# One-hots of a count matrix beside a gather: made in the middle of a round, or at the end of the round before

## The diff under test

`mid(r)` keeps slab add 0 and the one-hots of sub 2. A new `build_round(h, r)`, called behind the side work of round r, does the slab adds of round r's remaining subs and then makes the one-hots of the first two subs of round r + 1 (`begin`, which also holds the waits and the clearing at a slab's start). A new `with_build` joins it to the side work of both hops. So VectorE's order around a round is now: edge one-hots of round r + 1; slab add 0; one-hots of sub 2; AS add; side work; slab adds 1 and 2; one-hots of subs 0 and 1 of round r + 1. TensorE's, GpSimd's and SP's streams are as before, and so are the number and shape of all instructions.

```diff
--- before.py
+++ after.py
@@ -1557,30 +1557,44 @@
                 nc.vector.tensor_tensor(part, part, build_bank(s)[:, 0:CELLS].rearrange("p (t n) -> p t n", n=SUBW),
                                         ALU.add).then_inc(slab_added, 1)
 
+            def begin(s):
+
+                if s % SLAB_SUBS == 0:
+                    b = s // SLAB_SUBS
+                    if b == SLABS // 2:
+                        dve.wait_ge(table_written[1], 16 * TABLE_DMAS[1])
+                    if b:
+                        dve.wait_ge(slab_stored, 16 * b)
+                    nc.vector.memset(NN[:, 0:5100], 0.0).then_inc(cell_zero, 1)
+                    dve.wait_ge(cell_zero, b + 1)
+                cells_of(s)
+
             def building(h):
+
 
                 def mid(r):
                     subs = subs_of(h, r)
-                    for i, s in enumerate(subs):
-                        if s % SLAB_SUBS == 0:
-                            b = s // SLAB_SUBS
-                            if b == SLABS // 2:
-                                dve.wait_ge(table_written[1], 16 * TABLE_DMAS[1])
-                            if b:
-                                dve.wait_ge(slab_stored, 16 * b)
-                            nc.vector.memset(NN[:, 0:5100], 0.0).then_inc(cell_zero, 1)
-                            dve.wait_ge(cell_zero, b + 1)
-                        if i >= 2:
-                            add_cells(subs[i - 2])
-                        cells_of(s)
-                    for s in subs[-2:]:
+                    for s in subs[0:1]:
                         add_cells(s)
+                    for s in subs[2:]:
+                        begin(s)
                 return mid
+
+            def build_round(h, r):
+
+
+                for s in subs_of(h, r)[1:]:
+                    add_cells(s)
+                for s in subs_of(h, r + 1)[0:2]:
+                    begin(s)
+
+            def with_build(h, side):
+                return {r: lambda r=r: [side.get(r, lambda: None)(), build_round(h, r)] for r in range(ROUNDS)}
 
             beside_hop1[0] = lambda: [spread_subs(), cell_numbers()]
             first_kv = beside_hop1[1]
             beside_hop1[1] = lambda: [first_kv(), choose_path()]
-            add_pass(dve, st, 1, beside_hop1, mid=building(1))
+            add_pass(dve, st, 1, with_build(1, beside_hop1), mid=building(1))
             for s in range(GROUPS):
                 close_hop(s)
             for s in range(GROUPS):
@@ -1596,7 +1610,7 @@
                 dve.wait_ge(pv_free, V.n)
 
             head_products_out()
-            add_pass(dve, st, 2, {2 * t + 2: lambda t=t: accumulate(X, [t]) for t in range(T)}, mid=building(2))
+            add_pass(dve, st, 2, with_build(2, {2 * t + 2: lambda t=t: accumulate(X, [t]) for t in range(T)}), mid=building(2))
             dve.wait_ge(slab_stored, 16 * SLABS)
 
             def softmax(v, part, stat):
```

## The computation

```
xn = layernorm(x)
x = x + gcn(xn) + linear_attention(xn)                # gcn: two hops, edge weights
x = x + mixture_of_experts(layernorm(x))
xn = layernorm(x)
x = x + gin(xn) + linear_attention(xn)                # gin: sums over edges, weight 1, two times
x = x + routed_experts(x)

gcn:  h = x;  twice:  h = 0.5 * segment_sum(norm * h[src], dst) + 0.5 * x
gin:  h = (1 + eps) * h + segment_sum(h[src], dst)
```

## Baseline

| | us |
|---|---|
| median of 3 runs | 3194.84 |
| lowest, highest | 3193.8, 3196.0 |
| the profiled execution | 3192.5 |
| its span in the trace | 3190.7 |
| TensorE busy | 2532.3 (79%) |
| VectorE busy | 1402.2 (44%) |
| GpSimd busy | 1238.1 (39%) |
| ScalarE busy | 441.7 (14%) |

### One profiled run, no edit

How to read it: one execution, slowest core, us unless ns; L and a number is a source line. 1 busy time by engine, 2 the same in 40 slices (tenths; PEclk the granted TensorE clock), 3 DMA queues, 4 the chain that set the end, 5 groups by cost and what they waited for, 6 DMA issues and landing times.

```text
span 3190.7 us, 38780 instructions
## 1 busy us (share of the span) xinstructions
PE 2532.3 (79%) x13192; PEld 1919.3 (60%) x13192; DVE 1402.2 (44%) x3940; ACT 441.7 (14%) x938; POOL 1238.1 (39%) x1303
## 2 busy tenths in 40 slices
PE   4657777776666666689779998978888889999999
PEld 2445555565655555568545565577777766666666
DVE  7776767665765755533632212122222221331122
ACT  0200111111000000132421104300000001223322
POOL 0075767764777777110010000077777740000000
PEclk9977888887878878779889999999999999989999
DMA  2132443443344344010212210277777740000001
GB/s 98 41 91 77 135 127 102 132 127 109 104 137 137 104 136 137 26 33 1 75 48 71 73 47 27 83 206 209 210 209 209 209 124 1 20 11 10 10 11 41
DMA packets 104861, 299.71 MB, mean 94 GB/s; under 512 B 22173, under 2 KB 39573, under 8 KB 103305
## 3 DMA queue, kind: packets, MB, share of 16 engines
q0 software_dynamic: 74080, 220.55, 23.9%
q1 hardware_dynamic: 30633, 77.27, 7.3%
HBM read 257.26 MB, written 40.47 MB: 93 GB/s over the span
## 4 chain that ended last, share of the span: by engine, by line
PE 59%; DVE 15%; DMA 13%; issue 6%; POOL 3%; ACT 2%; DVEq 2%; POOLq 0%; SPq 0%; ACTq 0%
PE ps L1033 15%; PE ps L508 13%; DMA NN<-table,src_i 7%; PE ps L1005 7%; DMA rows<-table,src_i 6%; DVE onehot L606 4%; PE ps L1102 4%; PE ps L803 4%; PE ps L904 3%; PE ps L915 3%; PE ps L768 2%; POOL NN L452 2%; POOL rows L452 2%; DVE NN L1571 1%; PE ps L556 1%
## 5 line engine op out<-in xcount | busy, mean ns | idle before, releaser
L452 POOL DMA_INDIRECT rows<-table,src_i x936 | 912.1, 974 | 941.2 <-issue 789.9
L508 PEld LDWEIGHTS ps<-onehot,rows 128*128 128x128 f32 x4160 | 653.3, 222 | 233.3 <-issue 147.0
L508 PE MATMUL ps<-onehot,rows 128*128 128x128 f32 x4160 | 670.1, 308 | 134.5 <-DMA rows<-table,src_i 109.2
L803 PE MATMUL ps<-NN 128*128 128x500 bf16 x416 | 192.9, 464 | 253.1 <-DVE NN L1546 215.5
L508 PE MATMUL ps<-onehot,NN 128*128 128x128 f32 x2496 | 315.5, 280 | 75.1 <-DMA NN<-table,src_i 66.3
L508 PEld LDWEIGHTS ps<-onehot,NN 128*128 128x128 f32 x2496 | 290.4, 192 | 100.2 <-issue 75.7
L606 DVE TENSOR_SCALAR onehot<-iota_w,rel,wgt 128x128 f32<-128x128 f32 x1272 | 342.4, 361 | 3.7 <-DVE iota_w L646 2.4
L452 POOL DMA_INDIRECT NN<-table,src_i x312 | 296.0, 949 | 95.0 <-issue 48.1
L624 DVE TENSOR_TENSOR AS<-AS,ps 128x256 f32 (+1 forms) x156 | 79.7, 511 | 550.7 <-PE ps L508 542.9
L1033 PE MATMUL ps<-AS,WA 128*128 128x400 f32 (+1 forms) x768 | 258.0, 498 | 10.7 <-ACT NN L1246 5.1
L1557 DVE TENSOR_TENSOR NN<-NN,ps 128x500 f32 x208 | 140.7, 676 | 204.4 <-PE ps L803 204.2
(11 more groups left out here) (331 smaller groups left out, 2615.8 us busy)
## 6 DMA issues: line engine op xcount, KB each, us to landing
adjacency<-NN SPq DMA_DIRECT2D x8, 2550.0 KB
rows<-table,src_i POOLq DMA_INDIRECT x936, 2.8
onehot<-adjacency SPq DMA_DIRECT2D x20, 510.0 KB, 3.6
WA<-adjacency SPq DMA_DIRECT2D x20, 510.0 KB, 3.6
table<-NN SPq DMA_DIRECT2D x10, 640.0 KB, 3.7
table<-rows SPq DMA_DIRECT2D x6, 1024.0 KB, 4.5
NN<-table,src_i POOLq DMA_INDIRECT x312, 3.7
WA<-in_experts SPq DMA_DIRECT2D x6, 768.0 KB, 4.4
```

What stands on the lines that cost most here:

```text
L452: nc.gpsimd.indirect_dma_start(slot_of(h, j, k), None, table[h - 1][:, :], bass.IndirectOffsetOnAxis(index, 0)).then_inc(gathered[h - 1][( ...
L508: mm = nc.tensor.matmul(EDGE[j % 2][:, c * P:(c + 1) * P], row[:, c * P:(c + 1) * P], onehot[:, j % 2 * U + k, :], start=(k == 0 and c == ...
L803: nc.tensor.matmul(build_bank(s)[:, 0:CELLS], sources_in[:, n % CELL_RING, :], cells[:, n % CELL_RING, :], start=(j == 0), stop=(j == 1)). ...
```

## On the chip

Faster: a run takes 1.2% less time than it did.

| | kernel before, us | changed kernel, us |
|---|---|---|
| median (4 runs each) | 3194.32 | 3152.98 |
| lowest, highest | 3179.73, 3196.0 | 3149.87, 3157.43 |
| the profiled execution | 3192.5 | 3157.43 |
| its span | 3190.7 | 3155.7 |
| last add into AS, hop 1 | 742.4 | 704.9 |

The ratio is 0.9882, with a 95% interval from 0.9849 to 0.9914: 27 to 48 us faster. The forecast was 3159 us. Between the two profiled executions 35.1 us are gained, against 36 forecast. The ledger is short: hop 1 ends 37.5 us sooner, hop 2 37.2, the span 35.0. Hop 1's gathers take 37.0 us less; they also begin 1.5 us sooner, in work ahead of them that the change doesn't touch, and 1.0 us more lies between the last gather and the last add. Hop 2 is moved, not shortened.

The account below looks back on a forecast made before the run. TensorE and VectorE taking turns were taken to hold hop 1, GpSimd hop 2. 41.3 - 3 - 1.2 - 1 = 36 us off the profiled 3192.5 gives 3156.5; with 2.3 to the median, 3159 us, range 3148 to 3181.

Parts of the forecast that it names:

- The bound: Hop 1 is held by TensorE and VectorE taking turns, GpSimd idling 41.3 us; hop 2 by GpSimd, afterwards hop 1 too.
- Count one-hots early: In hop 1's building rounds, the first two subs' one-hots go ahead of the edge one-hots, at the end of the round before.
- The first build at 5.15 us instead of 5.84: In the round after normalising, TensorE's first build starts 5.15 us after the AS add at 645.04, instead of 5.84.
- The pair at 11.7 + 8.2 = 19.9 us: Hop 1's building rounds, with normalising 11.7 us and without 8.2, take 19.9 a pair instead of 23.1, below GpSimd's 20.7.
- the sign that TensorE waits for landed rows: Sign of being right: in hop 1 TensorE waits for landed rows instead; no size given.
- Slab 0 keeps 3 us of stall: Rounds behind bias adds in hop 1's slab 0 exceed GpSimd's pace, leaving 2.4 to 5.6 us of stall; 3 taken.
- Store and clearing: At a slab's start, the moved clearing still finds the store landed, with 19.4 of 24.1 us left between them: cost 0.
- the tail: Hop 1's last add trails GpSimd by 4.1 us and becomes like hop 2's 5.3: 1.2 us back.
- TensorE stays at its low clock: Rival, 0.15: hop 1's short rounds also run at the half clock level, 25 us of stall stay, gain 15 us: 3180.
- slower: Rival, 0.05: shorter gaps keep the half clock level through hop 1's building rounds, 15.1 us each: 79 us slower, 3274.
- Gathers get longer: Rival, 0.08: denser VectorE one-hots meet twice as many gathers, costing 19 us again; 17 us of gain left, 3178.
- Nothing changes: Rival, 0.05: hop 1's wait only moves to the third sub, as if VectorE were the true bound: 3195 us.

## Afterwards

### Why the prediction was right, point by point

**The bound.** That hop 1 stands still for 41.3 us because TensorE and VectorE take turns, and hop 2 not at all, is what the two half changes show: hop 1's order alone brings the whole gain, hop 2's order alone leaves its hop at 557 us in each profile. That GpSimd becomes the bound is shown by leaving gathers out. In the profile hop 1 gave 41.3 us less 3.8 of stall that stays, 1.0 of tail and 0.5 of longer gathers: 36.0, as summed. The 1.5 us ahead of hop 1 and the 2 lost behind hop 2 had no term. The 6 us between 3159 and the median of 3152.98 come from the step from a profiled execution to a median: the one before stood 2.3 us below the median of that time, the one after stands 4.5 above its own.

**Count one-hots early.** The cause was the right one: early one-hots give the gain by themselves, late slab adds give none.

**The first build at 5.15 us instead of 5.84.** This is the first of two terms wrong in size; slab 0's rounds, below, are the other. It came at 5.89, no earlier than before. VectorE was free at 3.28 where 3.14 was taken, and then stood idle 0.48 us ahead of the first slab add and 0.21 between the two, which the sum had put end to end. In the other round the gaps are 0.41 and 0.21, and the first build comes at 3.01 instead of 2.34. That the 0.4 to 0.8 us ahead of a first slab add is the loading of its offset into a register is read from the code, where that load stands right ahead of the add; the kernel before has it too, under the wait for builds that is now gone. No run tried it.

**The pair at 11.7 + 8.2 = 19.9 us.** It measured 12.06 + 8.63 = 20.7 in these rounds, and 20.2 to 20.7 over the building rounds of slabs 1 to 3. From the first build to the sixth took 5.79 us instead of 6.4, which made up for most of the gaps. The forecast needed only that the pair not exceed GpSimd's 20.7, and it came out just under that value, with next to no margin. That is why the sign that TensorE waits for landed rows hardly showed (9.9 us): it waits for edge one-hots instead, 37.3 us against 18.8. With early one-hots alone the margin is there, and so is that wait, 57.1 us.

**Slab 0 keeps 3 us of stall.** 3.8 in this profile, 0 in the second one of the change. The first lies in the range of 2.4 to 5.6 that the bias rounds gave, the second below it, and that the first does is in part luck. The eight rounds from the AS add at 206.39 to the one at 298.65 took 92.3 us, 9.5 more than GpSimd's pace, where the sum had 2.4 to 5.6; that the lead which two rounds of buffers give GpSimd took the rest is inferred, and the sum did not count it here. What differs between the two profiles is the clock, in the first of them 0.76 and in the second 1.00 over the same 14 us near the start of slab 0:

```profile
204.00:218.00 14.00, 10.89 (x51) 8.27 (x50) 9.32 (x29) 1.14 (x3) 10.95 (x11) 0.76 0.32 94
```

```profile
204.00:218.00 14.00, 10.73 (x71) 8.65 (x71) 10.40 (x29) 1.99 (x5) 10.95 (x11) 1.00 0.35 96
```

**Store and clearing, hop 2, the tail: 0, 0 and 1.2.** The store holds nothing up: the clearing's own idle time is 1.0 us, 0.91 before. Hop 2 takes 0.5 us more in its gathers. Hop 1's last add follows its last gather's end by 5.1 us instead of 4.1, so 1.0 of the 1.2.

**The rivals.** *TensorE stays at its low clock*, and *slower*: the clock rose in both slabs, so the half level didn't last. It is still there behind a long gap, and the hop bears it. Nor is a higher clock in slab 0 enough by itself: in the profile that ran hop 1's old order at 0.88 there, the hop kept 29.7 us of stall, and with late slab adds alone, at 0.84 there, it had 59.8. *Gathers get longer*: their mean is 993 and 965 ns where it was 992 and 963, with VectorE busy 78% of slab 0 instead of 66%. By the rule of the Trainium skill, "SBUF — State Buffer" (Who interferes with whom), that was weighed there, denser one-hots could have met more gathers; the trace shows no such growth here. *Nothing changes*: the wait does move, but not all of it. Of the 120.1 us that the slab adds waited, 18.5 stay as gaps and 67.1 come back ahead of the AS adds (112.4 for 45.3); 34.5 are gone.

### What to carry to other kernels

When two engines take turns inside a round, look for what the first makes for the second and move it ahead of work that nobody is waiting for yet; moving the consumer back instead, as the late slab adds did, can cost. The gain ends at the next bound, so work that out first (here GpSimd's 20.7 us a pair), and expect only the stall above it, not the wait that disappears: 120.1 us of waiting for builds were removed for 37 us, and most of the rest came back as VectorE's wait for products. When instructions are counted end to end in a place where they used to wait, add the gaps that the wait was hiding.

### What the runs showed of the hardware

**One program at two clock levels.** In slab 0 of the kernel before, rounds settle at 13.8 and 13.5 us with a granted clock of 0.74 to 0.75, in three of four profiles with that order; in the fourth they start alike and leave it. The stretches of that fourth one (hop 2's order changed, hop 1's as before), 14 us each:

```profile
204.00:218.00 14.00, 10.29 (x47) 8.00 (x46) 8.54 (x25) 1.08 (x2) 10.65 (x12) 0.74 0.33 97
218.00:232.00 14.00, 9.28 (x52) 7.59 (x52) 10.28 (x31) 1.30 (x3) 8.50 (x9) 0.87 0.30 85
232.00:246.00 14.00, 10.65 (x70) 8.56 (x69) 10.02 (x30) 2.17 (x4) 10.59 (x11) 0.99 0.33 94
```

The last of these stretches in the kernel before:

```profile
232.00:246.00 14.00, 10.66 (x51) 8.63 (x51) 8.84 (x27) 1.08 (x2) 9.33 (x9) 0.74 0.27 76
```

TensorE did 47 matmuls at 0.74 in the first, about as many as in the kernel before in that stretch (49, at 0.74), and then, at 0.87 and 0.99, did 52 and 70 (47 and 51 there, still at 0.74). A reading of these rows, not tried by itself, is that the two levels (1.2 and 2.4 GHz) feed back on the round: a build takes 0.58 us behind TensorE's long idling and 0.37 where the granted clock is 1.00, so VectorE waits longer, and TensorE then waits for VectorE. What tips it was not found. Hop 1's stall was 29.7 us there instead of 41.3, so 12 us can lie between two executions of one order on this account. The single executions of the kernel before lie up to 24 us apart, and their mean granted clock goes with the time: 0.902 to 0.904 in the nine of the 23 under 3192 us, 0.897 to 0.900 in the others.

**The level behind a gap.** In the changed kernel the build at 612.71, behind 3.25 us of idling, still takes 0.37 us; from 612.9 to 617.2 the granted clock is 0.60, with TensorE busy throughout; behind that it is 1.00 again.

**Gaps on VectorE.** 0.41 and 0.48 us ahead of a slab add behind an AS add and behind a normalising, 0.83 behind a bias add, 0.21 between two slab adds that each wait for the one before.
